# Two quantized separable convolutions: the second stage in passes of 32 rows, with 32x32 convolution tiles

**Profiler page.** The page is one execution under the profiler, slowest core; times in us unless marked ns, Lnnn a source line. Parts: engine busy times, 40 slices in busy tenths (PEclk is TensorE's granted clock), DMA queues, the critical chain, the costliest instruction groups (busy, mean ns, idle before and its releaser), DMA issues.

```text
span 2670.8 us, 106583 instructions
## 1 busy us (share of the span) xinstructions
PE 1393.2 (52%) x48296; PEld 805.5 (30%) x48296; DVE 1951.6 (73%) x1565; ACT 1430.6 (54%) x1187; POOL 129.4 (5%) x175
## 2 busy tenths in 40 slices
PE   0000039777777677777888888883223223232222
PEld 0000026555554422224555555551101001011000
DVE  8999969877777889996888888886445445445444
ACT  0000027666665588887999999984333333233332
POOL 0000002111111100000000000000000000000000
PEclk9999999988888899998999999996565655556565
DMA  9999979999999488886999999999999999999999
GB/s 394 426 426 426 426 313 418 427 427 428 403 387 395 192 296 291 290 288 182 259 262 260 263 258 265 258 320 411 430 430 430 429 429 429 429 429 429 430 429 406
DMA packets 147343, 969.55 MB, mean 363 GB/s; under 512 B 12912, under 2 KB 13168, under 8 KB 86896
## 3 DMA queue, kind: packets, MB, share of 16 engines
q1 hardware_dynamic: 126576, 742.71, 74.0%
q10 hardware_dynamic: 20736, 226.50, 20.0%
HBM read 667.17 MB, written 301.99 MB: 363 GB/s over the span
## 4 chain that ended last, share of the span: by engine, by line
DMA 50%; DVE 20%; PE 17%; issue 9%; ACT 3%; SPq 1%; DVEq 0%; ACTq 0%; POOL 0%; POOLq 0%
DMA arena<-x 25%; DMA arena<-ints 24%; PE psum L943 7%; DVE arena L686 6%; DVE arena L731 4%; DVE arena L650 3%; PE psum L953 3%; PE psum L929 3%; ACT arena L816 2%; PE psum L994 2%; DVE col L495 2%; PE psum L989 1%; PE psum L990 1%; DVE arena L546 1%; DVE arena L547 1%
## 5 line engine op out<-in xcount | busy, mean ns | idle before, releaser
L929 PE MATMUL psum<-arena,diag_pair 32*64 32x384 f16 x18432 | 431.4, 341 | 482.5 <-DVE arena L514 367.2
L885 ACT ACTIVATE arena<-psum,col 128x1536 f32<-128x1536 f32 x192 | 301.0, 1628 | 554.7 <-PE psum L960 504.4
L960 PE MATMUL psum<-arena,pw_mat 128*128 128x384 f16 x768 | 241.0, 473 | 613.5 <-DVE arena L662 549.7
L763 ACT ACTIVATE arena<-psum 128x1536 int16<-128x1536 f32 (+1 forms) x384 | 430.0, 1128 | 180.1 <-PE psum L929 127.9
L929 PEld LDWEIGHTS psum<-arena,diag_pair 32*64 32x64 f16 x18432 | 302.1, 110 | 611.7 <-issue 389.3
L662 DVE TENSOR_SCALAR arena<-arena,col 128x6144 int16<-128x6144 int16 x48 | 90.1, 1880 | 430.5 <-DMA arena<-ints 430.5
L943 PE MATMUL psum<-arena,diag 32*32 32x384 f16 x27648 | 366.5, 327 | 30.0 <-ACT arena L763 25.7
L495 DVE TENSOR_REDUCE col<-arena 128x1 f32<-128x3072 f32 x96 | 321.6, 3353 | 29.8 <-DMA arena<-x 29.2
L943 PEld LDWEIGHTS psum<-arena,diag 32*32 32x32 f16 x27648 | 301.1, 88 | 136.9 <-issue 117.6
L731 DVE TENSOR_TENSOR arena<-arena 128x3072 f32<-128x3072 f32 x96 | 318.0, 3352 | 15.4 <-ACT arena L885 15.1
L847 ACT ACTIVATE arena<-psum,col 128x1536 int16<-128x1536 f32 x192 | 313.9, 1635 | 19.1 <-PE psum L953 6.2
(11 more groups left out here) (88 smaller groups left out, 976.4 us busy)
## 6 DMA issues: line engine op xcount, KB each, us to landing
arena<-x SPq DMA_DIRECT2D x280, 1536.0 KB, 37.0
arena<-ints SPq DMA_DIRECT2D x144, 1536.0 KB, 10.6
out<-arena ACTq DMA_DIRECT2D x96, 1536.0 KB, 14.6
ints<-arena ACTq DMA_DIRECT2D x48, 1536.0 KB, 11.8
ints<-arena SPq DMA_DIRECT2D x192, 384.0 KB, 6.2
pww<-pw_w SPq DMA_DIRECT2D x1, 128.0 KB, 2.1
eye_sb<-eyes SPq DMA_DIRECT2D x1, 80.0 KB, 2.1
dwwq<-dw_q SPq DMA_DIRECT2D x1, 45.0 KB, 2.0
```

The lines of the kernel that those rows point to most:

```text
L763: nc.scalar.activation(dst, psum[:, bank:bank + banks, 0:TE], ACT.Copy, scale=BITS_ONE).then_inc(evacuated, 1)
L885: nc.scalar.activation(dst, src, ACT.Relu, bias=obias, scale=oscale).then_inc(p5_relu, 1)
L929: last = nc.tensor.matmul(dst.rearrange("p (r w) -> p r w", w=W), diag_pair[i * QUAD:(i + 1) * QUAD, 3 * m + kw, :], four_apart(img1_f16, ...
L960: last = nc.tensor.matmul(psum[:, bank + j, 0:TE], pw_mat[:, 1, :], src, start=True, stop=True)
```

**Old kernel.**

| of the kernel before | |
|---|---|
| median time | 2672.05 us |
| time of the profiled execution | 2672.62 us |
| its span in the trace | 2670.8 us |
| PE busy (weight loads apart) | 1393.2 us, 52% |
| DVE busy | 1951.6 us, 73% |
| ACT busy | 1430.6 us, 54% |
| GpSimd (POOL) busy | 129.4 us, 5% |
| moved by DMA | 969.55 MB, mean 363 GB/s |
| stage 2's matmuls (L929) | 18,432, 431.4 us busy |

**Reference program.**

```python
def fake_quant(x, bits):
    qmax = float(2 ** (bits - 1) - 1)
    scale = jnp.maximum(jnp.max(jnp.abs(x)) / qmax, 1e-08)
    q = jnp.clip(jnp.round(x / scale), -qmax - 1.0, qmax) * scale
    return x + jax.lax.stop_gradient(q - x)
...
y = qconv(x, w1, b1, groups=C, pad=1)     # depthwise 3x3
y = qconv(y, p1, pb1, groups=1, pad=0)    # pointwise 1x1
y = jax.nn.relu(y)
y = qconv(y, w2, b2, groups=C, pad=1)     # depthwise 3x3
y = qconv(y, p2, pb2, groups=1, pad=0)    # pointwise 1x1
return jax.nn.relu(y) + x
```

**Modification.** Passes of stage 2 have 32 rows: two blocks, one of DVE and one of ACT, and four steps. The convolution of a step is 16 tiles of 32x32 with nine taps, 144 matmuls, by the function that stage 4 uses, in place of 8 tiles of 32x64 with twelve, 96 matmuls. The waits are recounted. A `sem_inc` on `conv_begun` stands ahead of each step, as in stage 4. The conditions under which a block is written are the same expressions as before.

```diff
-    ROWS1, ROWS2 = 48, 32
+    ROWS1, ROWS2 = 32, 32
...
             def load2(n, m):
                 p, b = divmod(m - XS1, BPP)
-                if b < 2:
-                    sp.wait_ge(p2_quant_dve, 4 * NPASS1 * n + (2 * p + b + 1))
+                if b == 0:
+                    sp.wait_ge(p2_quant_dve, 2 * NPASS1 * n + (p + 1))
                 else:
                     sp.wait_ge(p2_quant_act, 2 * NPASS1 * n + (p + 1))
...
                 if p + 1 < NPASS1:
-                    pool.wait_ge(p2_quant_dve, 2 * (n + 1) + 1)
+                    pool.wait_ge(p2_quant_dve, n + 2)
                     nc.gpsimd.tensor_copy(rows1[:, ROWS1 + 1, 0:W], rows1[:, 1, 0:W]).then_inc(p2_below, 1)
...
             quant2(0, 0)
-            quant2(0, 1)
...
                 if k % PASS1 == 0:
-                    quant2(n, BPP * (k // PASS1) + 2)
+                    quant2(n, BPP * (k // PASS1) + BPP - 1)
...
-            def depthwise_pairs(k, bank):
-                for m in range(4):
-                    for kw in range(3):
-                        for jj in range(2):
-                            for i in range(NT):
-                                dst = psum[jj * 2 * QUAD:(jj + 1) * 2 * QUAD, bank + i, 0:TE]
-                                last = nc.tensor.matmul(dst.rearrange("p (r w) -> p r w", w=W),
-                                                        diag_pair[i * QUAD:(i + 1) * QUAD, 3 * m + kw, :],
-                                                        four_apart(img1_f16, i, k * SR + 2 * jj + m, kw),
-                                                        start=(m + kw == 0), stop=(m + kw == 5))
-                return last
-
-            def depthwise(k):
+            def depthwise(v, img, k, banks):
                 for tap in range(9):
                     kh, kw = divmod(tap, 3)
                     for j in range(NT):
                         for i in range(NT):
-                            bank = CONV_BANK + i + (k % 2 if i == NT - 1 else 0)
-                            dst = psum[j * QUAD:(j + 1) * QUAD, bank, 0:TE]
+                            dst = psum[j * QUAD:(j + 1) * QUAD, banks[i], 0:TE]
                             last = nc.tensor.matmul(dst.rearrange("p (r w) -> p r w", w=W),
-                                                    diag[i * QUAD:(i + 1) * QUAD, tap, :],
-                                                    four_apart(img2_f16, i, k * SR + j + kh, kw),
+                                                    diag[i * QUAD:(i + 1) * QUAD, v, tap, :],
+                                                    four_apart(img, i, k * SR + j + kh, kw),
                                                     start=(tap == 0), stop=(tap == 8))
                 return last
...
                     if k == 0:
                         pe.wait_ge(p2_above, n + 1)
-                    if k < 2:
-                        pe.wait_ge(p2_quant_dve, 2 * n + (k + 1))
-                    if k == 3:
+                        pe.wait_ge(p2_quant_dve, n + 1)
+                    if k == 1:
                         pe.wait_ge(p2_quant_act, n + 1)
                     if k == PASS1 - 1:
                         pe.wait_ge(p2_below, n + 1)
                     pe.wait_ge(p2_evac, PASS1 * n + (k - 1 + HEAD2_EVAC))
-                    depthwise_pairs(k, 4 * (k % 2)).then_inc(p2_conv, 1)
+                    pe.sem_inc(conv_begun, 1)
+                    depthwise(CONV1, img1_f16, k, range(4 * (k % 2), 4 * (k % 2) + NT)).then_inc(p2_conv, 1)
```

More of the change, by code:

```diff
@@ L67, in separable_convs @@
     NW = NCH * NWC
-    assert C == P and TE == 2 * W and TE <= 512 and NQ % XS == 0 and NQ2 % XS1 == 0 and NB % 2 == 0 and NCH % 3 == 0 and NWC * WE == HALF and BPP == 3 and PASS2 == SPC and PWE == 512
+    assert C == P and TE == 2 * W and TE <= 512 and NQ % XS == 0 and NQ2 % XS1 == 0 and NB % 2 == 0 and NCH % 3 == 0 and NWC * WE == HALF and BPP == 2 and PASS1 == 4 and PASS2 == SPC and PWE == 512
     x_ch = x.rearrange("b c h w -> b c (h w)")
@@ L102, in separable_convs @@
         pw_code = sb("pw_code", [P, 2, P], F16)
-        diag = sb("diag", [P, 9, QUAD], F16)
-        diag_pair = sb("diag_pair", [P, 12, 2 * QUAD], F16)
+        diag = sb("diag", [P, 2, 9, QUAD], F16)
         ident = sb("ident", [P, P], F16)
@@ L303, in load_y2 @@
                 sp.dma_start(yring[c % 3], ints[i, :, c].rearrange("c j n -> c (j n)")).then_inc(p5_in[c % 3], 16)
-            sp.wait_ge(p2_quant_dve, 2 * NPASS1 * NB)
+            sp.wait_ge(p2_quant_dve, NPASS1 * NB)
             sp.wait_ge(p2_quant_act, NPASS1 * NB)
@@ L399, in _ @@
                     nc.gpsimd.memset(rows1[:, ROWS1 + 1, 0:W], OFFSET).then_inc(p2_below, 1)
-            pool.wait_ge(p2_quant_dve, 2 * NPASS1 * NB)
+            pool.wait_ge(p2_quant_dve, NPASS1 * NB)
             pool.wait_ge(p2_quant_act, NPASS1 * NB)
@@ L440, in _ @@
             nc.vector.memset(xmax_acc, 0.0)
-            nc.vector.memset(diag_pair[:], 0.0)
             nc.vector.memset(ymax_acc[:], -3.0e38)
@@ L457, in _ @@
             dve.wait_ge(w_codes, 1)
[L458 to L467, removed]
+            for v in range(2):
+                last = nc.vector.tensor_tensor(diag[:, v], eye_sb[:, None, 0:QUAD].to_broadcast([P, 9, QUAD]),
+                                               dw_code[:, v, :, None].to_broadcast([P, 9, QUAD]), ALU.mult)
             last.then_inc(w_diag, 1)
@@ L1010, in conv4 @@
                 pe.sem_inc(conv_begun, 1)
-                depthwise(k).then_inc(p4_conv, 1)
+                banks = [CONV_BANK + i for i in range(NT - 1)] + [CONV_BANK + NT - 1 + k % 2]
+                depthwise(CONV2, img2_f16, k, banks).then_inc(p4_conv, 1)
             def pw4(n, k):
```

**After the run.** The kernel now needs 5.7% more time.

The changed kernel takes 2823.97 us (median of four runs, 2823.47 to 2830.23) against 2672.2 for the kernel before on the same chip: ratio 1.0573, 95% interval 1.0553 to 1.0593, 151.8 us longer.

A forecast was written before the change was run, and what follows sets the result against it. Stage 2, held by DMA before, becomes bound by a serial chain: 40 x 14.5 + 8 x 11 = 668, with 17 of start and tail 685 us, 132 more than 553; 2805 us expected, 8 times in 10 between 2745 and 2880.

The forecast's parts named there:

- step 3: Stage 2, last step of a four-step pass: needs the row below, copied by GpSimd from the next pass's first block; 2.0 us.
- steps 1 and 2: Stage 2, convolution steps between ScalarE's block and the vector engine's next block: 2.0 us each in the chain.
- DMA held the stage before: Stage 2 of the kernel before: queues at 428 GB/s, share 1.01, with slack on PE, DVE and ACT; 553 us.
- An inner pass: Stage 2, 32-row pass: eviction, both quantizations, GpSimd copy, three steps and handoffs in series, 14.5 us against 11.0 of DMA.
- the handoffs: Stage 2, passing work between engines within an inner pass: about 0.5 us of its 14.5.
- Eight last passes: Stage 2, the last pass of each image: needs no GpSimd copy of the row below, about 11 us each.
- The sum of 685 us: Stage 2 as a whole: 40 x 14.5 + 8 x 11 = 668, with some 17 us of start and tail.
- start and tail: The two ends of stage 2, outside its passes: some 17 us added to 668.
- The lower clock: Stage 2: PE idles more in each pass, and steps at its lower clock could add some tens of us.
- The cheaper convolution step: Stage 2: 144 matmuls a step, about 2.0 us at full clock against 2.17, but off the path before.
- The copy of 1.74 us: Stage 2: GpSimd's copy of the row below outlasts the vector instruction beside it and adds 1.74 us to the chain.
- The strongest way to the other side: Stage 2: eight queued blocks hide handoffs, DMA sets the pace, cheaper steps shorten the end, 2645 us; chance of faster 0.05.

**Why the prediction was right.**

The prediction had a slower kernel, 2805 us with a range of 2745 to 2880, because passes of four steps turn work that had been hidden into one chain; 2824.0 us were measured. The main cause of the outcome is that chain. A pass of 32 rows has only two blocks. The vector engine may write the next pass's first block only after step 2, the last step (3) needs a row copied from that block, and ScalarE's block can only follow that last step; so step 3, ScalarE's eviction and block, steps 1 and 2, the vector block and GpSimd's copy stand one behind the other, 15.3 us, where two thirds of a 48-row pass had taken 554.8 / 48 = 11.6. When the row below was quantized straight from x, so that step 3 waited neither for the block nor for the copy, the kernel took 2714.6 us: 109 of the 152 us came back. How the other 43 divide was not separated. With the 32-row passes alone and the old tiles it took 2861.9 us, so the loss does not need the new tiles.

Point by point:

- *DMA held the stage before, while the engines had slack, and would not hold it after.* DMA fell from 427 GB/s to some 330, and ScalarE's waits for x, 63 us before, were gone. The slack was read too widely: of the two stretches of 50 us read before, the vector engine was busy for 49.0 us in one and 35.8 in the other.
- *An inner pass (any but the last of an image) of 14.5 us.* GpSimd's 40 copies start 15.28 us apart on average within an image. One term was mis-sized: step 3, put at 2.0 us, took 2.88 on average over the 40 inner passes. In a pass looked at closely it took 3.19, at a granted clock of 0.50, the 1.2 GHz level, after 3.9 us without a matmul. Steps 1 and 2, put at 4.0 together, took 4.02 on average (3.63 at full clock in that pass); the handoffs, put at 0.5, came to about 0.56 in that pass.
- *Eight last passes of 11 us.* Between the last copy of an image and the first of the next lie 26.5 us on average; less an inner pass, that is 11.2.
- *The sum of 685 us for the stage.* It took 704.4. The passes make 40 x 15.28 + 8 x 11.2 = 701, so start and tail were about 4 us, not the 17 of the prediction, for which no row was given: the chain was 33 us too short in the sum, and the ends some 13 too long. That the second error took back part of the first was luck.
- *The lower clock "could add some tens of us".* It did. Step 3 lasted 2.88 us on average where it followed a stop of 4.0 us, in the 40 inner passes, and 1.88 where it followed step 2 without a stop, in the eight last ones: 40 us on the chain, which covers the 33 us that the sum's chain was short of. With the row below copied by the vector engine, the stop was 2.4 us and step 3 took 2.19. Over the whole stage the matmuls were 432 us busy, where the same number in the fourth stage takes 366.5.
- *The cheaper convolution step lay off the path before.* In passes of 48 rows with 32x32 tiles, even a convolution without a third of its taps ran no faster than the kernel before (2680.1 and 2675.1 us). In passes of 32 rows, where three steps stand in the chain, the new tiles gave 38 us (2861.9 with the old ones, 2824.0 with the new).
- *The copy of 1.74 us, outlasting the vector instruction beside it.* The 40 copies took 1.40 to 1.80 us, median 1.74. When the vector engine itself copied the row in 0.21 us, the wait for the row fell by 1.6 us a pass; the whole kernel gained only 34 us, as the constant row at the end of an image then came late, 25.7 us, and the waits for ScalarE's block grew by 18. The Trainium skill's page "SBUF — State Buffer" ("Who interferes with whom") says that a vector instruction with two SBUF inputs contends with a GpSimd instruction that reads SBUF, and that the order of issue decides which of the two is blocked; the trace agrees: a copy of the same shape took 0.35 us beside no such instruction, and 1.74 us where it started just behind one.
- *The strongest way to the other side*, that the eight blocks read ahead would hide the handoffs, fails for what the ring holds: x was there, as ScalarE no longer waited for it, but its place in the single buffer of rows was not free: the vector engine waited for a step of TensorE before 44 of its 48 blocks.

What the prediction did not see is why the two halves belong together. With the 32x32 tiles in passes of 48 rows the kernel took 2902 us, because PE's loop body grew from 1,152 to 1,728 instructions and was in part read anew through the instruction queue (121 packets instead of 11), with 319 us in which PE stood still and no engine released it. The kernel before, with nothing but its loop body doubled, took 2943 us in the same way (180 packets, 318 us), and passes of 48 rows with 32x32 tiles but six of the nine taps, again 1,152 instructions, took 2680 us with 11 packets. The shorter pass holds 32x32 tiles in the old size of code, and the chain is the price.

**What to carry to other kernels.**

Before a pass over a single buffer is made shorter, count the steps between the last reader of a place and the first user of what is written there next; halo rows and the last block need slack, and a stage that is bound by DMA with idle engines can become bound by latency with the engines idler still. A halo row that is derived from the source, not copied from a neighbour's finished block, takes two links out of such a chain. And count the instructions of a loop body as one counts bytes: here a body of 1,152 matmuls and weight loads was not read again, and one of 1,728 was in part, at a cost of 230 us.

**What the runs showed of the hardware.**

- A PE loop body of 1,152 matmuls and weight loads ran 32 or 48 times with 11 packets in the instruction queue; one of 1,728, 32 times, with 121, and one of 2,304, 16 times, with 180. The additional packets are of 16.4 KB (1.80 MB / 110). With the longer bodies PE often stops between groups of 127 matmuls with their weight loads, by up to 8.2 us; with the body of 1,728, DMA was full in some of these stops (a share of 0.99 from 643.3 to 649.6 us) and idle in others (0.02 from 605.9 to 608.5 us). The longer bodies cost 230 and 268 us.
- The Trainium skill's page "Runtime: NRT & Kernel Launch" ("Instruction fetch mechanics") has instructions refilled in blocks of 16 KiB, 256 instructions; the size of the packets and of the groups agrees. It gives PE an instruction memory of 2,048 instructions; here a loop of 1,728 was already read again in part.
- A GpSimd copy of one row takes 1.74 us when a vector instruction with two inputs starts just ahead of it (706.60 and 706.82 us in the timeline of the changed kernel, the first two lines) and 0.35 us while the vector engine is idle (the last line: the copy of the row above, in the kernel whose row below is quantized straight from x):

```profile
706.60 1.75 DVE L537 TENSOR_TENSOR arena<-arena 128x3072 int16<-128x3072 int16 x1
706.82 1.74 POOL L396 COPY arena<-arena 128x192 int16<-128x192 int16 x1 [11.81 <-DVE arena L505]
```

```profile
606.58 0.35 POOL L389 COPY arena<-arena 128x192 int16<-128x192 int16 x1 [12.62 <-ACT arena L778]
```
